# Routing joined to the normalisation, lists merged by one maximum, and the shared expert's output stored as the second sum table

### Which function is being tuned?

```python
def _L1_ffn_ref(x, gate_w, w1, w2, w3, sw1, sw2, sw3):
    xf = x.reshape(-1, D)
    scores = jax.nn.softmax(xf @ gate_w.T, axis=-1)
    gate_vals, idx = jax.lax.top_k(scores, TOPK)
    ...
    buf = jnp.full((E, CAPACITY), N, dtype=jnp.int32)
    buf = buf.at[fe, pos].set(ft.astype(jnp.int32), mode='drop')   # the first 128 tokens of each expert
    xe = xpad[buf]
    h = jax.nn.silu(jnp.einsum('ecd,eid->eci', xe, w1)) * jnp.einsum('ecd,eid->eci', xe, w3)
    ye = jnp.einsum('eci,edi->ecd', h, w2)
    ...
    routed = (op * gate_vals.reshape(-1)[:, None]).reshape(N, TOPK, D).sum(axis=1)
    z = jax.nn.silu(xf @ sw1.T) * (xf @ sw3.T) @ sw2.T
    return (routed + z).reshape(Bb, Tt, D)
...
x = x + _L1_ffn_ref(_layernorm(x, axis=-1), ...)
```

### What was edited?

The routing's instructions are now put behind those of the normalisation, engine by engine, in the same program, and each tile's logits are issued three tiles behind its transposes; the transposes take the banks of the shared expert. The two halves' lists are merged by one maximum of one list with the other reversed. Each round of the first selection leaves out eight more columns on the left. The shared expert's output is halved and copied by ScalarE, and stored to the second sum table, whose token rows are no longer zeroed; x is stored to the first table at the start of the routing instead of in the experts' program. The order of the softmax and of the gate steps on VectorE changes too.

```diff
-def norm_block(..., keep=None, load=None, make=None):
+def norm_block(..., keep=None, load=None, make=None, then=None):
...
-                for t in range(TILES):
-                    pe.wait_ge(xr_ready, t + 1)
...
+                for t in range(TILES if then is None else TILES + behind):
+                    if t < TILES:
+                        pe.wait_ge(xr_ready, t + 1)
...
+                    if then and t >= behind:
+                        pe.wait_ge(stored, (t - behind + 1) * KD)
+                        then.logits(pe, t - behind)
+                if then:
+                    then.tensor(pe)
...
-            norm_block(nc, g, layer, keep=xn[:, :, 0:D])
-            route_block(nc, g, a, f"{layer}_route", xn, xn_rows, x_rows, idx, weights)
+            route = route_parts(nc, g, a, f, xn, xn_rows, x_rows, idx, weights)
+            norm_block(nc, g, layer, keep=xn[:, :, 0:D], then=route)
...
     def sync(sp):
...
+        sp.dma_start(x_rows[0][0:TOKENS, :].rearrange("(t p) d -> p t d", p=P), g.x[:]).then_inc(pads, 16)
         sp.wait_ge(made, 4)
         sp.dma_start(xn_rows[TOKENS:TOKENS + CAP, :], zrow[:]).then_inc(pads, 16)
-                for rows in x_rows[1:]:
-                    sp.dma_start(rows.rearrange("(t p) d -> p t d", p=P),
-                                 zrow[:, 0:D].unsqueeze(1).to_broadcast([P, TILES + 1, D])).then_inc(pads, 16)
+        for rows in x_rows:
+            sp.dma_start(rows[TOKENS:TOKENS + CAP, :], zrow[:, 0:D]).then_inc(pads, 16)
         sp.wait_ge(scores_ready, 2)
         sp.dma_start(xn_rows[0:TOKENS, :].rearrange("(t p) d -> p t d", p=P), xn[:]).then_inc(stored, 16)
         for e_ in range(WEIGHTS):
             weights.load(e_)
+        for c in range(shared.rounds):
+            shared.store(sp, c, x_rows[1])
+        shared.all_stored(sp)
...
     def scalar(act):
...
+        for j in range(shared.chunks):
+            shared.tanh(act, 0, j)
+        for c in range(shared.rounds):
+            for u in range(shared.tiles):
+                shared.keep(act, c, u)
+                if u < shared.chunks and c + 1 < shared.rounds:
+                    shared.tanh(act, c + 1, u)
...
         def beside():
             asked[0] += 1
-            if asked[0] % 16 and done[0] < beside_steps:
-                shared_step(done[0])
+            while done[0] * 27 < hidden_steps * asked[0] and done[0] < hidden_steps:
+                shared.hidden(dve, *divmod(done[0], shared.chunks))
                 done[0] += 1
 
         def descend(values, width, out, ready):
             for n in range(CAP // 8):
                 top8 = out[:, n * 8:(n + 1) * 8]
-                largest = V.max(top8, values[n % 2][:, 0:width])
+                largest = V.max(top8, values[n % 2][:, n * 8:width])
...
-                n_left = st.mark(V.match_replace(values[(n + 1) % 2][:, 0:width], top8, values[n % 2][:, 0:width], 0.0))
+                n_left = st.mark(V.match_replace(values[(n + 1) % 2][:, n * 8:width], top8, values[n % 2][:, n * 8:width], 0.0))
...
         softmax_max(0)
-        softmax_max(1)
         scores(0)
+        softmax_max(1)
         choose(0)
...
         descend(val, U * P, found, found_ready)
-        st.mark(V.tensor_copy(both[0][:, 0:CAP], found[0:NE, :]))
         dve.wait_ge(moved, 1)
-        st.done(V.tensor_copy(both[0][:, CAP:2 * CAP], R[0][0:NE, 0:CAP]))
-        descend(both, 2 * CAP, merged, merged_ready)
+        V.tensor_tensor(merged[:], found[0:NE, :], R[0][0:NE, 0:CAP][:, ::-1], ALU.max).then_inc(merged_ready, 1)
...
-    def add(dve, c, u):
-        n = c * UT + u
-        dve.wait_ge(y_ready, n + 1)
-        nc.vector.scalar_tensor_tensor(out=g.x[:, n, :], in0=y[n % 2][:], scalar=0.5, in1=g.x[:, n, :],
-                                       op0=ALU.mult, op1=ALU.add).then_inc(y_added, 1)
+    def keep(act, c, u):
+        n = c * UT + u
+        act.wait_ge(y_ready, n + 1)
+        wait(act, y_stored[c % 2], 16 * (c // 2))
+        nc.scalar.activation(kept[c % 2][:, u, :], y[n % 2][:], ACT.Copy, scale=0.5).then_inc(y_kept, 1)
+
+    def store(sp, c, rows):
+        sp.wait_ge(y_kept, (c + 1) * UT)
+        sp.dma_start(rows[c * NT:(c + 1) * NT, :].rearrange("(t p) d -> p t d", p=P), kept[c % 2][:]).then_inc(y_stored[c % 2], 16)
...
 def experts_block(nc, g, a, layer, xn_rows, idx, x_rows, weights):
...
-                sp.dma_start(x_rows[0][0:TOKENS, :].rearrange("(t p) d -> p t d", p=P), g.x[:]).then_inc(x_moved, 16)
...
-                pool.wait_ge(x_moved, 16)
```

More of the change, by code:

```diff
@@ L116, with __init__ @@
 class SharedParts:
-    def __init__(self, sync, gate_up, project, tanh, hidden, add, y_added, rounds, tiles, chunks):
+    def __init__(self, sync, gate_up, project, tanh, hidden, keep, store, all_stored, turns, rounds, tiles, chunks):
         self.sync, self.gate_up, self.project, self.tanh = sync, gate_up, project, tanh
-        self.hidden, self.add, self.y_added = hidden, add, y_added
-        self.rounds, self.tiles, self.chunks = rounds, tiles, chunks
+        self.hidden, self.keep, self.store, self.all_stored = hidden, keep, store, all_stored
+        self.turns, self.rounds, self.tiles, self.chunks = turns, rounds, tiles, chunks
+class RouteParts:
+    def __init__(self, turns, sync, gpsimd, logits, tensor, scalar, vector):
+        self.turns, self.sync, self.gpsimd, self.logits = turns, sync, gpsimd, logits
+        self.tensor, self.scalar, self.vector = tensor, scalar, vector
 class Shared:
@@ L169, with norm_block @@
 NT = TILES // 2
-def norm_block(nc, g, layer, second=None, scale=None, bias=None, residual=False, keep=None, load=None, make=None):
+def norm_block(nc, g, layer, second=None, scale=None, bias=None, residual=False, keep=None, load=None, make=None, then=None):
     halves = range(2)
-    ring = 4
+    ring, behind = 4, 3
     POOL_TILES = 6
@@ L180, in norm_block @@
         xr = None if keep is not None else [s.sb(f"xr{i}", [P, D]) for i in range(ring)]
-        ps = [s.ps(f"ps{i}", [P, KD, P]) for i in range(ring)]
+        ps = [s.ps(f"ps{i}", [P, KD, P]) for i in range(ring)] if then is None else then.turns
         stats_ready, dve_steps = s.sem("stats_ready"), s.sem("dve_steps")
@@ L197, in _ @@
                     load(sp)
+                if then:
+                    then.sync(sp)
             @block.vector
@@ L244, in _ @@
                     dve.wait_ge(added_late, TILES - POOL_TILES)
+                if then:
+                    then.vector(dve)
             @block.gpsimd
@@ L277, in _ @@
                     pool.wait_ge(added, POOL_TILES)
+                if then:
+                    then.gpsimd(pool)
             @block.tensor
             def _(pe):
-                for t in range(TILES):
-                    pe.wait_ge(xr_ready, t + 1)
[L283 to L286, removed]
+                for t in range(TILES if then is None else TILES + behind):
+                    if t < TILES:
+                        pe.wait_ge(xr_ready, t + 1)
+                        wait(pe, stored, (t - ring + 1) * KD)
+                        for k in range(KD):
+                            last = nc.tensor.transpose(ps[t % ring][:, k, :], normed(t)[:, k * P:(k + 1) * P], g.ident[:])
+                        last.then_inc(turned, 1)
+                    if then and t >= behind:
+                        pe.wait_ge(stored, (t - behind + 1) * KD)
+                        then.logits(pe, t - behind)
+                if then:
+                    then.tensor(pe)
             @block.scalar
@@ L299, in _ @@
                 act.wait_ge(stored, TILES * KD)
+                if then:
+                    then.scalar(act)
 def wait(engine, sem, value):
@@ L2075, in load, with route_parts @@
         self.nc.sync.dma_start(self.w2[i][:].rearrange("p k n -> p (k n)"), self.a["w2T"][e]).then_inc(self.loaded[i], 16)
[L2078 removed]
+def route_parts(nc, g, a, s, xn, xn_rows, x_rows, idx, weights):
     U = TILES // 2
     two = range(2)
[L2083 to L2113, removed]
[L2114 to L2269 removed]
@@ L2275, in shared_expert @@
-def shared_expert(nc, g, a, layer, s):
+    gwT = s.sb("gate_w", [P, KD, NE])
+    zrow = s.sb("zero_rows", [P, D + NE])
+    order = s.sb("order", [P, U * P])
+    slot = s.sb("slot", [P, 1])
+    nm, sm, rs = (s.sb(n, [P, TILES]) for n in ("nmax", "sum", "rsum"))
+    e, sc, left = (s.sb(n, [P, U, 2, NE]) for n in ("e", "scores", "left"))
+    mask = s.sb("mask", [P, U, 2, NE])
+    top = s.sb("top", [P, TILES, 8])
+    val = [s.sb(f"val{i}", [P, U * P]) for i in two]
+    found = s.sb("found", [P, CAP])
@@ new lines, in route_parts @@
+    merged = s.sb("merged", [NE, CAP])
+    filler = s.sb("filler", [P, NE])
+    R = [s.ps(f"R{r}", [P, 512]) for r in two]
+    (loaded, pads, made, scores_ready, stored, logits_out, max_ready, exp_ready, mask_ready, mask_turned, val_ready,
+     found_ready, moved, merged_ready, merged_turned, idx_ready) = (s.sem(n) for n in (
```

(167 more changed lines are left out.)

71 lines of the change are left out of this document (removed).

### What does the profiler show before the change?

The page is one execution under the profiler, slowest core; times in us unless marked ns, Lnnn a source line. Parts: engine busy times, 40 slices in busy tenths (PEclk is TensorE's granted clock), DMA queues, the critical chain, the costliest instruction groups (busy, mean ns, idle before and its releaser), DMA issues. The chain is left out here.

```text
span 4420.8 us, 75366 instructions
## 1 busy us (share of the span) xinstructions
PE 3863.7 (87%) x26574; PEld 3348.4 (76%) x26574; DVE 2670.7 (60%) x5892; ACT 1496.7 (34%) x4491; POOL 1028.2 (23%) x1686
## 2 busy tenths in 40 slices
PE   6999999996678999998799999987768599997675
PEld 5888888885546999997499999966545389996454
DVE  6777777775876555555755555583463355555632
ACT  3444444443544222222522222243212244443122
POOL 1111111110011333332033333302027500000175
PEclk9999999997788999999899999988889799998898
DMA  1000000000010100001100000000349600002497
GB/s 61 9 10 9 10 9 10 10 2 29 29 41 20 34 33 33 33 33 28 49 20 30 33 33 33 33 29 10 117 114 257 169 1 1 1 1 78 122 250 179
DMA packets 148588, 221.89 MB, mean 50 GB/s; under 512 B 26025, under 2 KB 102505, under 8 KB 147578
## 3 DMA queue, kind: packets, MB, share of 16 engines
q1 hardware_dynamic: 123194, 174.72, 12.5%
q0 software_dynamic: 25152, 44.06, 4.9%
HBM read 182.22 MB, written 36.50 MB: 49 GB/s over the span
## 5 line engine op out<-in xcount | busy, mean ns | idle before, releaser
L1594 PE MATMUL ssm_pBC<-ssm_x_inner_high,ssm_w_bc_high 128*128 128x256 f32 x2304 | 701.2, 304 | 8.7 <-DVE ssm_w_bc_low L1759 8.7
L1594 PE MATMUL ssm_pBC<-ssm_x_inner_low,ssm_w_bc_high 128*128 128x256 f32 x2304 | 643.0, 279 | 0.0
L1594 PE MATMUL ssm_pBC<-ssm_x_inner_high,ssm_w_bc_low 128*128 128x256 f32 x2304 | 641.6, 278 | 0.0
L1594 PEld LDWEIGHTS ssm_pBC<-ssm_x_inner_high,ssm_w_bc_high 128*128 128x128 f32 x2304 | 436.5, 189 | 11.5 <-issue 8.9
L1594 PEld LDWEIGHTS ssm_pBC<-ssm_x_inner_low,ssm_w_bc_high 128*128 128x128 f32 x2304 | 437.4, 190 | 2.4
L1594 PEld LDWEIGHTS ssm_pBC<-ssm_x_inner_high,ssm_w_bc_low 128*128 128x128 f32 x2304 | 435.8, 189 | 0.0
L2396 POOL DMA_INDIRECT x_rows<-moe_exp_out,moe_token_of_slot x128 | 203.1, 1587 | 74.3 <-issue 35.2
L874 POOL TENSOR_TENSOR attn_a_oss_eps<-attn_a_oss,attn_a_eps_o 128x4 f32<-128x4 f32 x64 | 13.4, 209 | 877.0 <-ACT attn_a_on L779 877.0
L2387 POOL DMA_INDIRECT moe_exp_xe<-xn_rows,moe_token_of_slot x128 | 133.4, 1042 | 266.4 <-issue 148.4
L313 POOL TENSOR_TENSOR ssm_carrier<-all_ones 128x1 f32<-128x1 f32 x96 | 43.0, 448 | 637.1 <-PE ssm_pG L1617 637.1
L1742 ACT ACTIVATE ssm_BC<-ssm_pBC,ssm_bc_bias_now 128x256 f32<-128x256 f32 x96 | 45.5, 474 | 422.3 <-PE ssm_pBC L1594 422.3
(11 more groups left out here) (522 smaller groups left out, 12197.4 us busy)
## 6 DMA issues: line engine op xcount, KB each, us to landing
moe_w<-in_w13T SPq DMA_DIRECT2D x128, 352.0 KB, 4.1
ssm_w_bc<-in_xw_bc SPq DMA_DIRECT2D x78, 512.0 KB, 5.5
moe_w<-in_w2T SPq DMA_DIRECT2D x128, 192.0 KB, 4.9
attn_a_w_stage<-in_w_qkvg SPq DMA_DIRECT2D x56, 128.0 KB, 2.1
xn_rows<-moe_first_xn SPq DMA_DIRECT2D x2, 2560.0 KB
x_rows<-moe_route_zero_rows SPq DMA_DIRECT2D x2, 2176.0 KB, 8.7
x_rows<-all_x SPq DMA_DIRECT2D x2, 2048.0 KB, 8.6
all_x<-x_rows SPq DMA_DIRECT2D x8, 512.0 KB, 4.9
```

The source lines that it names most:

```text
L1594: last = mm(pBC[q][:, h, :], ws[w_part][:, k, h, :], xm[x_part][:, k, ds((m % HB) * SEQ, SEQ)], start=(k + h + w_part + x_part == 0), stop ...
```

### How fast was the old version?

| | |
|---|---|
| median of 3 runs | 4426.31 us |
| the profiled execution | 4422.55 us, span 4420.8 us |
| busy, share of the span | PE 87%, PEld 76%, DVE 60%, ACT 34%, POOL 23% |
| mean granted TensorE clock | 0.94 |
| all_x<-x_rows (final sum), 512.0 KB each | 4.9 us from issue to landing |
| x_rows<-all_x (experts' program), 2048.0 KB each | 8.6 us from issue to landing |

### What did the forecast say?

Experts start only when routing's token list is ready, and the shared expert's matmuls pace the first selection. Per layer 15 + 3 + 4 + 2 - 1.5 = 22.5 us, 45 us for two: 4381 us, range 4364 to 4398 us.

### What happened to the run time?

Change in run time: -1.2%.

The changed kernel takes 4370.62 us (median of 4 runs, 4370.27 to 4383.34), the kernel before 4427.47 us (4 runs, 4423.5 to 4431.34): 0.9879 of the time, 95% interval [0.9859, 0.9899], 56.9 us less. The profiled executions span 4368.6 and 4420.8 us, 52.2 us apart, and both traces can be cut at the same instructions. Layers 1 and 2 are the first and the second mixture layer. "Start" runs from the first statistics of the normalisation to the first selection's first maximum, "first selection" to the end of its last maximum, "merge" to the finished list of tokens, "experts" from the first gather to the first load of the sum.

A forecast was written before the change was run, and what follows sets the result against it.

The forecast's parts named there:

- the merge: Second selection in each mixture layer's routing: 15.1 us of VectorE work shrinks to one maximum and a short move, about 15 us less per layer.
- the first selections: First selection in routing: the shared expert's matmuls keep the pace to the last gate step; ends near 67 instead of 70 us.
- the starts: Start of routing: products run between the transposes, one program boundary falls away, first-half scores move: about 4 us less per layer.
- the store: Experts' first microseconds: taking the 2 MB store of x out of them may give 2 us per layer.
- lost at the end: Program end: last shared tiles must be projected, copied and stored (4.9 us to land), about 1.5 us later than the list.
- The danger named: Program ends: ScalarE's copies and late stores, behind expert weights, hold each over 20 us; experts then compete: about 4430 us.

### Why was the prediction right, and where its terms were off?

**The main cause is the merge of the two lists.** The forecast was 4381 us (4364 to 4398), 45 us less; the change brought 56.9 us, ratio 0.9879 [0.9859, 0.9899]. With the one-maximum merge alone put into the kernel before, it took 4400.61 against 4430.95 us: 30.3 us of the gain. The forecast's term was 15 us per layer, read from a stretch in which VectorE was busy 15.1 us and TensorE 0.8 us of 18; the traces give 14.98 us in each layer. Work that nothing overlaps comes back in full.

**The sum came out partly by luck.** Over both layers the forecast's terms were 30 us for the merge, 6 for the first selections, 8 for the starts, 4 for the store and 3 lost at the end, 45 in all; the traces give 30.0, 1.6, 12.4, 10.2 and 1.0, 53.2 in all. The forecast of 4381 us was 10 us too high. The selections fell 4.4 us short and the starts came out 4.4 us over, the latter because one of the two starts ran at a higher clock, which the forecast did not foresee. That these two cancel is luck; what stays over is the store, and an end that cost less.

**The first selection gains almost nothing although VectorE has 5.6 us less to do: right, and sharper than forecast.** The step was that the shared expert's chain through TensorE, ScalarE's tanh and VectorE's gate steps sets the length up to the last gate step, and only what follows it gets shorter: 3 us. The mechanism held. VectorE's busy time fell from 57.65 to 52.07 us, its idle time ahead of the gate steps rose from 11.4 to 16.2 us, and the selection shrank by 0.9 and 0.7 us. With half of the gate and up products left out, it fell to 61.3 and 65.6 us with VectorE's instructions unchanged. With all 1024 columns put back it grew by only 0.88 and 0.79 us, while the shorter lists take 1.8 us off VectorE's busy time (19.5 + 18.1 to 18.6 + 17.2 us). The size failed because TensorE's own time was taken as unchanged, and with it the last gate step at 59 us into the selection; it came after 60.95 us. The same 176 matmuls kept TensorE busy for 60.50 us where it had been 58.69, at a mean clock of 0.93 where it had been 0.98. Windows of the whole first selection: layer 1 of the kernel before, both layers of the kernel before with the one-maximum merge put in, which leaves this selection as it was, and layer 1 of the changed kernel (length, busy PE, PEld, DVE, ACT, POOL with instructions, clock, DMA share, GB/s):

```profile
3181.99:3252.19 70.20, 58.69 (x176) 32.36 (x176) 57.85 (x86) 5.95 (x10) 0.00 (x0) 0.98 0.46 139
3184.12:3254.33 70.21, 58.69 (x176) 32.38 (x176) 57.85 (x86) 5.95 (x10) 0.00 (x0) 0.98 0.47 139
4067.27:4139.72 72.45, 60.94 (x176) 33.74 (x176) 57.85 (x86) 5.95 (x10) 0.00 (x0) 0.93 0.46 134
3179.56:3248.86 69.30, 60.50 (x176) 33.92 (x176) 52.07 (x70) 12.10 (x26) 0.00 (x0) 0.93 0.51 164
```

The unchanged selection took 2.2 us longer where TensorE was busy 2.2 us longer at the lower clock. In all four layers with the old selection (the kernel before, with and without the one-maximum merge) the length is TensorE's busy time and 11.5 us; in the six layers with the new one, of the changed kernel, of it with the store of x put back, and of it with transposes added ahead of the first tile, it is TensorE's busy time and 8.8 us. At equal TensorE time the change is thus worth 2.7 us, close to the 3 forecast, and some 2 us of it were lost because TensorE took longer at the lower clock. Why TensorE needed over 60 us in all six of these layers, and in only one of the four old ones, was not tested. The additions' move to ScalarE and the shorter lists, so large in the diff, brought about 1.6 us together in both layers.

**The start: 4 us forecast, 2.9 and 9.5 us measured.** The forecast expected the routing's first products between the transposes, and one program boundary less, to bring 4 us. Part of that is visible: in the kernel before, TensorE waited 3.22 us (3.83 us in layer 2) for the routing's weights, which were requested only when the routing's own program began. In the joined program it does not wait for them.

```profile
3156.61 13.01 PE L2145 MATMUL moe_route_R<-moe_route_gate_w,all_xT 128*128 128x64 f32 x64 [3.22 <-DMA moe_route_gate_w<-in_gate_wT]
```

But what the start gains depends on the level of the clock, which the forecast did not consider. In the first layer TensorE worked the interleaved stage at a granted clock of 0.50, the lower of its two levels (1.2 GHz), and the start took 39.5 us; in the second it soon rose to 1.00, and the start took 33.7 us. Over the twelve mixture layers of the traces that keep the joined programs, six starts are 39.1 to 39.5 us and six 33.2 to 35.0 us, none between. With transposes added ahead of the first tile, one layer had its stage at 1.00 and took 33.2 us, the other fell to 0.50 after TensorE had waited 2.6 us, and took 39.1 us. So, against 42.3 and 43.2 us before, the start gains about 3 us at the low level and some 5 us more at the high one; no run joins the programs and does nothing else. In the changed kernel the clock rose 3.5 us after the stage's first product in layer 2, and 22 us after it in layer 1, where the shared expert's products had begun 2.7 us before. The Trainium skill, in "TensorE: Matmul & The Clock Gate", Part 1, says that the point at which the clock rises varies from run to run, by about half a microsecond; it varied here too, but by far more. It also says that sustained work raises the clock; here 15 us of unbroken work at 0.50 (window of the kernel after below) did not, and the measurement decides. That the changed kernel's one run at 4383 us beside three at 4370 us comes from such a start was not shown; a run with later gate steps whose two starts were both long took 4384 us.

**The store of x ahead of the gathers: 2 us per layer forecast, about 3.5 us measured.** With the store put back into the experts' program the first product came 7.58 instead of 3.03 us after the first gather, the DMA engines full meanwhile. From the kernel before to the changed one the experts' program became 3.4 and 6.8 us shorter; over the traces of all runs it took 229.5 us on average with the store and 226.0 us without, in overlapping ranges. The forecast gave its 2 us without a working; the first product came 4.4 us earlier, and on average some 3.5 us of that were kept. The Trainium skill, in "DMA: Bandwidth & Descriptors", "Issuing engines are not separate DMA queues", says that transfers run on the same engines and interleave whoever issues them; GpSimd's gathers, late behind SyncE's store, agree.

**The price at the end: 1.5 us per layer forecast, 0.5 us measured.** The late stores of the shared output were taken to land 4.9 us after their issue, from the final sum's loads; they land after 2.8 us (median), the DMA engines standing idle ahead of the last of them, and the way from the list to the first gather grew from 1.9 to 2.4 us. The danger named, that these stores hold the program back by 20 us behind the expert weights, did not come. But the price is real: when the selection was 1.6 and 3.6 us shorter (three instead of six steps behind the last gate step), the merge waited for TensorE's last projections and the gather for the stores, and, counted from the selection's first maximum, the first gather came 1.9 us later in one layer and 0.1 us earlier in the other.

Window of the kernel after, interleaved stage of layer 1 and of layer 2 (length, busy PE, PEld, DVE, ACT, POOL with instructions, clock, DMA share, GB/s):

```profile
3150.00:3165.00 15.00, 15.00 (x79) 15.00 (x78) 5.23 (x11) 5.46 (x16) 2.14 (x4) 0.50 0.14 49
4027.00:4034.00 7.00, 7.00 (x70) 7.00 (x69) 3.43 (x9) 4.18 (x11) 0.48 (x2) 1.00 0.19 64
```

The same kind of instructions, 79 in 15 us at 0.50 and 70 in 7 us at 1.00: TensorE is never idle in either.

### What carries over to other kernels?

Price a removed serial stretch in full when the windows show no other engine busy in it; price work removed beside another engine's chain by what lies behind that chain's last link, however busy the engine was, and at the time that the other engine will then take, which need not be the time it took before. When a stage that TensorE bounds begins after an idle stretch, forecast it at both clock levels and widen the range by the difference.

### What did the runs show of the hardware that was not expected?

- A stage of small float32 matmuls and transposes that kept TensorE busy without a gap stayed at a granted clock of 0.50 for 15 us in one layer and ran at 1.00 in the other of the same execution: 39.5 against 33.7 us for the stage around it.
- One and the same selection took 70.2 us where TensorE's 176 matmuls were busy 58.7 us at a mean clock of 0.98, and 72.45 us where they were busy 60.9 us at 0.93.
- Taking half of the shared expert's gate and up matmuls out lowered TensorE's mean clock in the selection from 0.93 to 0.83 in one layer and from 0.91 to 0.76 in the other, and the selection shrank by only 8.0 and 4.2 us.
- VectorE's maximum of eight took 1.23 us over 1024 columns, 1.10 us over 904 and 0.42 us over 256: a quarter of the columns takes a third of the time.
